# A residual kept turned between four layers, and a second attention whose mask and sum of exponentials are matmuls

## The chip, the cores and the metric

The program runs on one Trainium2 chip, on 8 NeuronCores at once. Each core does its own share of the batch with its own copy of the weights and nothing passes between the cores. The metric is the device time in microseconds of the slowest core.

## The reference

Four layers, each added to the residual x, of 64 sequences of 32 tokens, 256 wide. A core has 8 sequences, that is 256 tokens.

```python
x = x + L0_attn(L0_cond(x))        # gated slot attention, 16 heads of 128, out through Wo
x = x + L0_ffn(L0_cond2(x))        # LoRA MLP, then a ternary MLP (w1, w3, w2)
x = x + L1_attn(L1_cond(x))        # 16 heads of 16, causal softmax, W_dense, b_dense
x = x + L1_ffn(L1_cond2(x))        # one expert per sequence, then an 8-bit MLP

# L1_attn
qkv = h @ W_qkv + b_qkv            # rotary on the first 4 of each head's 16 q and k channels
scores = where(causal, -inf, q @ k.T * 0.25)
out = softmax(scores) @ v
return out @ W_dense + b_dense
```

## The kernel before

The kernel is written in Bass: five instruction streams (SyncE for transfers, GpSimd, TensorE, ScalarE, VectorE), each in a fixed order, with semaphores between them. There is no planner: what stands ahead in a stream goes ahead. Tokens are two groups `g` of 128. The PSUM has 8 banks of 128x512 fp32, `banks[:, n, :]`, and every stage names them anew.

The four stages are `attention0`, `mlp0`, `attention1` and `mlp1`. Each has functions `sync`, `gpsimd`, `tensor`, `scalar` and `vector`, and a stage's function follows the same engine's function of the stage before in that engine's stream.

**The residual.** `xres` holds it as it arrives, 128 tokens on the partitions by 256 channels, for each group. The projections of a stage need it turned, channels on the partitions. So in the kernel before, after each of the first three layers VectorE adds the layer's output out of PSUM to `xres` (L775, L1212, L1566), TensorE turns the four 128x128 blocks (L1065, L1315, L1652), and ScalarE copies them out (L1104, L1442, L1724). An fp32 transpose is one pair of a weight load (PEld in the profile) and a matmul (PE); an fp32 matmul is two such pairs. I call one load with its matmul a pair.

**`attention0`** runs 8 steps. `heads_out` (L506) multiplies by `wo` and accumulates all steps in bank 6, `YS`. `warm` (L118) issues bf16 matmuls on zeros, as many as the constants `WARM_...` say; `WARM_HS` of them stand ahead of the first projections.

**`mlp0`** first makes `xT` in two parts (`xT_hi` by ScalarE L1104, `xT_lo` by VectorE L1183), runs the LoRA MLP (L997) and the ternary MLP (`f_gates` L1045, `f_down` L1057).

**`attention1`** interleaves the attention with `turn_w(0)` to `turn_w(8)` (L1326, L1329, L1333), which turn the weights of the last layer; `w1_high` on ScalarE (L1450) and `w1_low` on VectorE (L1505) take them out of PSUM. Scores use banks 4 to 7, which `turn_w(0)` to `turn_w(3)` have used before, so `scores(0)` waits for four `w1_low`. TensorE's order is turn_x, turn_w(0), turn_w(1), rank (L1340), condition (L1348, L1351), turn_w(2), project_qk of both groups (L1357), project_v (L1363), turn_w(3), turn_qk of both groups (L1374), scores(0) (L1384), turn_w(4), scores(1), turn_w(5), values(0) (L1394), turn_w(6), turn_w(7), turn_o(0) (L1401), values(1), dense(0) (L1407), turn_o(1), turn_w(8), dense(1). `scores(g)` and `values(g)` are 64 fp32 matmuls each on small tiles of the array, so 128 pairs each. Between them VectorE adds the mask (L1538), takes the maximum (L1541), subtracts it (L1543), ScalarE takes the exponential (L1473), VectorE turns it by 32x32 blocks (L1549), sums it (L1552), inverts the sum (L1555) and scales the output (L1560). `turn_e(1)` waits until `values(0)` has read the one buffer `eT`.

**`mlp1`**: turn_x of both groups (L1652), experts(0), experts(1) (L1658, L1662), then per group VectorE's row maximum (L1769 and following), ScalarE's `y_round` (L1728), `turn_y` (L1669), ScalarE's copy (L1724) and `gate_up` (L1676, L1677).

## Time and profile before

| | us |
|---|---|
| median of 3 runs | 234.51 (233.86 to 235.35) |
| the profiled execution, as timed | 233.04 |
| its span, slowest core (core 7) | 231.2 |
| spans of the 8 cores | 225.4 to 231.2 |
| TensorE matmul busy | 202.7 (88%) |
| VectorE busy | 150.3 (65%) |
| ScalarE busy | 95.3 (41%) |
| GpSimd busy | 108.0 (47%) |

Busy shares are over all four stages. Which wait ends last differs from stage to stage, so the rows further down are read stage by stage: the chain of waits, followed back from the last instruction, tells which engine the end is waiting for; the timeline tells what stands around it.

### The profile page before, as it was taken

How to read it: one execution, taken by the hardware profiler on the slowest of the kernel's cores; microseconds unless marked ns; L12 is line 12 of the kernel's file. 1: busy time of each engine (PE TensorE's matmuls, PEld its weight loads, DVE VectorE, ACT ScalarE, POOL GpSimd, SP SyncE). 2: the span in 40 equal slices, each digit the busy share in tenths (PEclk: the TensorE clock that was granted, in tenths of full speed). 3: DMA queues.
4: the chain of work that ended last, by engine and by line, in shares of the span. 5: the costliest groups of instructions: out<-in, count | busy, mean ns of one | idle time of the engine just before them, and what ended most of it. 6: DMA issues, size and time to landing. Idle time of an engine off the chain costs nothing.

```text
span 231.2 us, 5219 instructions; the slowest of 8 cores (225.4 to 231.2 us)
## 1 busy us (share of the span) xinstructions
PE 202.7 (88%) x2140; PEld 156.6 (68%) x2140; DVE 150.3 (65%) x272; ACT 95.3 (41%) x192; POOL 108.0 (47%) x104
## 2 busy tenths in 40 slices
PE   7696979998999999797979789999687899789894
PEld 2375748675878787474655569999586758585652
DVE  0218977886869595969695238996855236873393
ACT  2133523716373645655645113233185314233463
POOL 3223892958587777756486600882344700000000
PEclk9899999999999999999999799999999799859999
DMA  5499998894145005230000047993000000000001
GB/s 146 134 255 305 350 337 298 271 302 200 17 167 181 4 0 184 72 122 0 3 0 3 1 124 250 283 332 117 0 0 0 0 4 0 6 6 0 3 0 45
DMA packets 6327, 26.15 MB, mean 113 GB/s; under 512 B 752, under 2 KB 2752, under 8 KB 4512
## 3 DMA queue, kind: packets, MB, share of 16 engines
q1 hardware_dynamic: 5312, 23.32, 31.1%
q0 software_dynamic: 704, 2.13, 2.7%
q10 hardware_dynamic: 288, 0.37, 0.8%
q8 instruction: 17, 0.28, 0.5%
q14 instruction: 6, 0.05, 0.1%
HBM read 25.55 MB, written 0.26 MB: 112 GB/s over the span
## 4 chain that ended last, share of the span: by engine, by line
PE 54%; DVE 12%; POOL 8%; issue 7%; ACT 4%; POOLq 0%; DVEq 0%; ACTq 0%
PE banks L997 11%; PE banks L421 5%; PE banks L409 5%; PE banks L506 3%; PE banks L118 3%; PE banks L457 3%; PE banks L535 2%; POOL rstd L345 2%; POOL w_lo L320 2%; PE banks L1357 2%; PE banks L1394 2%; POOL es_lo L336 1%; PE banks L478 1%; POOL og L350 1%; DVE og L801 1%
## 5 line engine op out<-in xcount | busy, mean ns | idle before, releaser
L320 POOL TENSOR_TENSOR w_lo<-w_lo_raw,w_hi 128x1024 fp32r<-128x1024 f32 x12 | 29.7, 2480 | 8.8 <-ACT w_hi L611 8.8
L118 PE MATMUL banks<-zeros 128*128 128x512 bf16 x78 | 23.0, 443 | 1.3 <-POOL zeros L305 1.3
L611 ACT ACTIVATE w_hi<-w_lo_raw 128x1024 fp32r<-128x1024 f32 x18 | 18.9, 1050 | 5.7 <-DMA w_lo_raw<-in_w_slices 5.7
L980 POOL DMA_INDIRECT we_own<-in_we,expert_rows x8 | 10.8, 1346 | 15.7 <-DMA w1r<-in_w1i 13.8
L330 POOL TENSOR_TENSOR turned<-turn_x1c,turn_x2s 128x512 f32<-128x512 f32 x7 | 9.1, 1297 | 16.4 <-DVE turn_x2s L743 16.4
L506 PE MATMUL banks<-wo,ogT_s 128*128 128x256 f32 x64 | 16.6, 388 | 0.0
L118 PEld LDWEIGHTS banks<-zeros 128*128 128x128 bf16 x78 | 8.4, 112 | 10.8 <-issue 4.8
L421 PE MATMUL banks<-w_lo_raw,hs_f 128*128 128x512 f32 x32 | 15.2, 595 | 0.0
L766 DVE RECIPROCAL enz<-banks 128x128 f32<-128x128 f32 x16 | 15.0, 943 | 0.0
L409 PE MATMUL banks<-hs_f,w_lo_raw 128*128 128x256 f32 x64 | 14.8, 379 | 0.0
L1646 POOL TENSOR_TENSOR row<-row 128x1 f32<-128x1 f32 x2 | 0.4, 195 | 29.9 <-DVE row L1772 29.9
L603 ACT ACTIVATE ogT_s<-banks,gn_half 128x512 f32<-128x512 f32 x8 | 5.5, 688 | 20.7 <-PE banks L457 20.7
L409 PEld LDWEIGHTS banks<-hs_f,w_lo_raw 128*128 128x128 f32 x64 | 12.0, 190 | 1.8 <-issue 0.3
L506 PEld LDWEIGHTS banks<-wo,ogT_s 128*128 128x128 f32 x64 | 11.6, 197 | 1.6 <-ACT ogT_s L603 0.3
L341 POOL TENSOR_TENSOR exz<-ex,enz 128x256 f32<-128x256 f32 x8 | 5.9, 738 | 11.6 <-ACT ex L641 11.5
L641 ACT ACTIVATE ex<-ok,mn 128x64 f32<-128x64 f32 x32 | 8.5, 337 | 6.8 <-DVE mn L811 6.8
L336 POOL TENSOR_TENSOR es_lo<-es,es_hi 128x256 fp32r<-128x256 f32 x8 | 9.7, 1207 | 2.2 <-ACT es_hi L623 2.1
L997 PE MATMUL banks<-xT_hi,w_hi 128*128 128x256 f32 x36 | 10.3, 287 | 0.3 <-DVE xT_lo L1183 0.3
L409 PE MATMUL banks<-hs_hi,w_hi 128*128 128x256 f32 x32 | 9.1, 285 | 1.3 <-POOL w_lo L320 1.3
L997 PE MATMUL banks<-xT_lo,w_hi 128*128 128x256 f32 x36 | 10.2, 283 | 0.0
L345 POOL TENSOR_TENSOR rstd<-mse,mhalf 128x4 f32<-128x4 f32 x8 | 9.2, 1149 | 2.0 <-DVE mse L794 2.0
L997 PE MATMUL banks<-xT_hi,w_lo 128*128 128x256 f32 x36 | 10.1, 281 | 0.0
(267 smaller groups left out, 594.0 us busy)
## 6 DMA issues: line engine op xcount, KB each, us to landing
w_lo_raw<-in_w_slices SPq DMA_DIRECT2D x12, 1024.0 KB, 9.8
tern_raw<-in_w SPq DMA_DIRECT2D x3, 768.0 KB, 11.5
wo<-in_wo SPq DMA_DIRECT2D x1, 2048.0 KB, 26.2
wo<-in_att_w SPq DMA_DIRECT2D x1, 1536.0 KB, 7.9
w1r<-in_w1i SPq DMA_DIRECT2D x1, 1408.0 KB, 9.0
w_lo_raw<-in_w_slices SPq DMA_DIRECT2D x2, 512.0 KB, 6.3
w2r<-in_w2i SPq DMA_DIRECT2D x1, 704.0 KB, 5.3
wo<-in_att_b SPq DMA_DIRECT2D x1, 512.0 KB, 10.2
```

What stands on the lines that cost most here:

```text
L118: pe.matmul(bank, m.zeros[:, 0:P], m.zeros[:, :], start=True, stop=True)
L320: pool.tensor_tensor(low_part(n, 1), raw(n, 1), high(n, 1).bitcast(F32), ALU.subtract).then_inc(w_low_b, 1)
L330: pool.tensor_tensor(to[:, :, 0, :], x1c, x2s, ALU.subtract)
L336: pool.tensor_tensor(es_lo[:, :], es[:, :], es_hi[:, :].bitcast(F32), ALU.subtract).then_inc(s_second, 1)
L345: pool.tensor_tensor(s.rstd[:, :], s.mse[:, :], s.mhalf[:, :], ALU.pow).then_inc(o_rstd, 1)
L409: x = pe.matmul(banks_of(j)[half][:, p * TOK:(p + 1) * TOK], w[:, slot, at:at + P], h[:, c, :], start=(n == 0), stop=(n == len(terms) - 1))
L421: x = pe.matmul(bank[:, :], h[:, c, toks], w[:, slot, at:at + QW], start=(n == 0), stop=(n == len(terms) - 1))
L506: x = pe.matmul(YS[:, i % G * D:(i % G + 1) * D], ogT_s[:, i % 2, h * P:(h + 1) * P], m.wo[:, i // G * HQ + h, :], start=(i == 0 and h == ...
L611: act.activation(high(n, half), raw(n, half), ACT.Copy).then_inc(w_first, 1)
L766: dve.reciprocal(enz[:, cols], SC[:, SW:2 * SW][:, cols]).then_inc(z_rec, 1)
L980: pool.indirect_dma_start(m.we[:, b, :], None, a["we"], bass.IndirectOffsetOnAxis(ap=m.expert_row[:, b:b + 1], axis=0)).then_inc(experts_i ...
L997: q = pe.matmul(out_, x[n], y[k], start=start and j == 0, stop=stop and j == 2)
```

## The change

What it does, by parts:

- At the start TensorE also puts the turned input into bank 6 by four fp32 matmuls with the identity; `WARM_HS` is 2 and no longer 6.
- `heads_out` and `dense` swap their operands, so that their outputs come out turned: two 128-column matmuls in the place of one 256-column matmul. `f_down` swaps too, with as many matmuls of 256 columns as before.
- After `attention0`, ScalarE reads bank 6 directly; the add L775 and the transposes L1065 are gone. ScalarE also copies bank 6 to `xres`, behind `u_hi`. SyncE and GpSimd wait for the last `heads_out`, no longer for the adds.
- VectorE's last operation of `mlp0` writes `attention1`'s `xT`; turn_x (L1315) and its copy are gone.
- `attention1`: four bf16 matmuls per group with the identity put the mask into the score banks ahead of the scores; the sum of exponentials is a 17th column of the values' product; GpSimd makes the mask and the ones, and no longer adds the bias of `dense` to `xres`; that bias is now added in `y_out`, by two 128x128 operations per group. The groups are staggered in another order, on TensorE, ScalarE and VectorE.
- `mlp1`: `experts` reads the turned residual directly. The transposes back (turn_x) stand behind experts(1), and ScalarE's copy of them stands ahead of the first `y_round`.

The diff, without the renaming of semaphores, the layout of the inputs and what is only moved into other buffers:

```diff
-WARM_FIRST, WARM_HS, WARM_OG, WARM_Y = 15, 6, 8, 4
+WARM_FIRST, WARM_HS, WARM_OG, WARM_Y = 15, 2, 8, 4
...
         q.then_inc(hsT_mm, 1)
+        for g in range(G):
+            for c in range(KD):
+                at = c * TOK + g * P
+                pe.matmul(YS[:, at:at + P], xres[:, g, c * P:(c + 1) * P], ident, start=(g == 0 and c == 0), stop=False)
...
-                x = pe.matmul(YS[:, i % G * D:(i % G + 1) * D], ogT_s[:, i % 2, h * P:(h + 1) * P],
-                              m.wo[:, i // G * HQ + h, :], start=(i == 0 and h == 0), stop=(i == LAST and h == HQ - 1))
+                for c in range(KD):
+                    at = c * TOK + i % G * P
+                    x = pe.matmul(YS[:, at:at + P], m.wo[:, i // G * HQ + h, c * P:(c + 1) * P],
+                                  ogT_s[:, i % 2, h * P:(h + 1) * P], start=False,
+                                  stop=(i == LAST and h == HQ - 1 and c == KD - 1))
             if part[1] == HQ:
...
-        def y_out(g):
-            dve.wait_ge(y_mm, STEPS)
-            dve.tensor_tensor(xres[:, g, :], YS[:, g * D:(g + 1) * D], xres[:, g, :], ALU.add).then_inc(y_add, 1)
...
         last_norm()
-        for g in range(G):
...
-    XB, AD, ZB, YB = [banks[:, n, :] for n in range(4)]
-    GB, UB = [banks[:, n, :] for n in (4, 5)], [banks[:, n, :] for n in (6, 7)]
+    AD, ZB, YB, XB = [banks[:, n, :] for n in (1, 2, 3, 6)]
+    GB, UB = [banks[:, n, :] for n in (4, 5)], [banks[:, n, :] for n in (0, 7)]
+    x_kept = m.xres[:, :, :].rearrange("p g d -> p (g d)")
...
-        sp.wait_ge(l0.y_add, G)
+        sp.wait_ge(l0.y_mm, STEPS)
...
-                for r in range(G):
-                    at = e * TOK + r * P
+                for c in range(KD):
                     for part in range(2):
-                        q = pe.matmul(YB[:, r * D:(r + 1) * D], hT[part][:, k % 2, at:at + P], t2[:, j, :],
-                                      start=(j == 0 and part == 0 and r == 0), stop=(j == HC - 1 and part == 1 and r == G - 1))
+                        q = pe.matmul(YB[:, c * TOK:(c + 1) * TOK], t2[:, j, c * P:(c + 1) * P],
+                                      hT[part][:, k % 2, e * TOK:(e + 1) * TOK],
+                                      start=(j == 0 and part == 0 and c == 0), stop=(j == HC - 1 and part == 1 and c == KD - 1))
             q.then_inc(dn_mm, 1)
 
...
 
-        for g in range(G):
-
-            pe.wait_ge(l0.y_add, g + 1)
-            for c in range(KD):
-                q = pe.transpose(XB[:, c * TOK + g * P:c * TOK + (g + 1) * P], xres[:, g, c * P:(c + 1) * P], ident)
-        q.then_inc(xT_tr, 1)
...
-        act.wait_ge(xT_tr, 1)
+        act.wait_ge(l0.y_mm, STEPS)
         act.activation(flat(xT[0]), XB[:, :], ACT.Copy).then_inc(xT_first, 1)
         act.wait_ge(u_mask, 1)
         act.activation(flat(u_p[0]), flat(um), ACT.Copy).then_inc(u_first, 1)
+        act.activation(x_kept, XB[:, :], ACT.Copy).then_inc(x_out, 1)
...
-        dve.scalar_tensor_tensor(out=flat(xres), in0=YB[:, :], scalar=scl[:, 8:9], in1=flat(xres),
+        dve.wait_ge(x_out, 1)
+        dve.scalar_tensor_tensor(out=flat(m.att.xT), in0=YB[:, :], scalar=scl[:, 8:9], in1=x_kept,
                                  op0=ALU.mult, op1=ALU.add).then_inc(x_add, 1)
...
-        def bias(g):
-            pool.wait_ge(xT_tr, 1)
-            pool.wait_ge(m0.att_in, 32)
-            pool.tensor_tensor(xres[:, g, :], xres[:, g, :], bden, ALU.add).then_inc(b_add, 1)
...
+        pool.tensor_scalar(last.ident_b[:, :], ident, 1.0, None, ALU.mult).then_inc(set_up, 1)
+        pool.tensor_scalar(s.later_b[:, :], m.const("cneg"), 1.0, None, ALU.mult).then_inc(set_up, 1)
+        pool.memset(v[:, :, :, HD:HD + 1], 1.0).then_inc(set_up, 1)
...
+        def project_v(g):
+            for c in range(KD):
+                q = pe.matmul(V[:, g * D:(g + 1) * D], cT[:, c, g * P:(g + 1) * P], wqkv[:, c, 2 * D:3 * D],
+                              start=(c == 0), stop=(c == KD - 1))
...
-                pe.wait_ge(v_ev, 1)
+                pe.wait_ge(qkT_ev, 2)
...
+        def mask(g):
+            pe.wait_ge(set_up, A1_SET["later_b"])
+            pe.wait_ge(s_sub, g)
+            for r in range(4):
+                pe.matmul(S[:, r, :].rearrange("p (a j) -> p a j", a=4), last.ident_b[:, :],
+                          s.later_b[:, :].unsqueeze(1).to_broadcast([P, 4, T]), start=True, stop=False)
...
-            pe.wait_ge(s_cut, g)
             for a_ in range(4):
                 for b in range(BPG):
                     for r in range(4):
                         rows, cols = slice(32 * r, 32 * r + HD), slice(b * T, (b + 1) * T)
                         q = pe.matmul(S[cols, r, a_ * T:(a_ + 1) * T], qT[rows, g, a_, cols], kT[rows, g, a_, cols],
-                                      start=True, stop=True, tile_position=(32 * r, b * T))
+                                      start=False, stop=(a_ == 3), tile_position=(32 * r, b * T))
...
+            pe.wait_ge(set_up, A1_SET["v_ones"])
...
-                    q = pe.matmul(O[g][rows, h * HD:(h + 1) * HD], s.eT[rows, n, :], v[rows, g, h * HD:(h + 1) * HD],
+                    q = pe.matmul(O[g][rows, h, :], s.eT[rows, n, :], v[rows, g, h, :],
...
-            for c in range(KD):
-                q = pe.matmul(Y[g], s.oT[:, c, :], wden[:, c, :], start=(c == 0), stop=(c == KD - 1))
+            for n in range(KD):
+                for c in range(KD):
+                    q = pe.matmul(Y[g][:, n * P:(n + 1) * P], wden[:, c, n * P:(n + 1) * P], s.oT[:, c, :],
+                                  start=(c == 0), stop=(c == KD - 1))
...
-        turn_x()
         turn_w(0)
         turn_w(1)
         rank()
...
         turn_w(2)
         project_qk(0)
         project_qk(1)
-        project_v()
         turn_w(3)
         turn_qk(0)
-        turn_qk(1)
+        project_v(0)
         pe.wait_ge(w_low, 4)
         pe.wait_ge(sw2_ev, 1)
+        mask(0)
         scores(0)
+        project_v(1)
+        turn_qk(1)
+        pe.wait_ge(v_ev, 1)
         turn_w(4)
+        mask(1)
         scores(1)
         turn_w(5)
         values(0)
-        pe.wait_ge(s_cut, 2)
+        pe.wait_ge(s_sub, 2)
...
-        copy(flat(xT[:, :, :]), XT, xT_tr, 1, xT_ev)
...
         qk_out(1)
         soft(0)
         w1_high(4)
+        soft(1)
         w1_high(5)
-        soft(1)
...
-            dve.wait_ge(v_mm, 1)
-            dve.tensor_tensor(v[:, :, :], V.rearrange("p (g d) -> p g d", g=G),
-                              bqkv[:, 2 * D:3 * D].unsqueeze(1).to_broadcast([P, G, D]), ALU.add).then_inc(v_ev, 1)
+            dve.wait_ge(v_mm, G)
+            dve.tensor_tensor(v[:, :, :, 0:HD], V.rearrange("p (g h d) -> p g h d", g=G, d=HD),
+                              heads(bqkv[:, 2 * D:3 * D]).unsqueeze(1).to_broadcast([P, G, NH, HD]), ALU.add).then_inc(v_ev, 1)
...
-            dve.tensor_tensor(s.s[:, :, :].rearrange("p (r a) j -> p r a j", r=4), S[:, :, 0:4 * T].rearrange("p r (a j) -> p r a j", a=4),
-                              m.const("cneg").unsqueeze(1).unsqueeze(1).to_broadcast([P, 4, 4, T]), ALU.add).then_inc(s_cut, 1)
-            dve.wait_ge(s_cut, g + 1)
-            link(m, dve, dve.tensor_reduce(s.mx[:, :], s.s[:, :, :], AX.X, ALU.max))
+            by_bank = s.mx[:, :].rearrange("p (r a) -> p r a", r=4)
+            dve.tensor_reduce(by_bank, s_heads, AX.X, ALU.max).then_inc(s_max, 1)
+            dve.wait_ge(s_max, g + 1)
             dve.wait_ge(s_exp, g)
-            dve.tensor_tensor(s.sh[:, :, :], s.s[:, :, :], s.mx[:, :].unsqueeze(2).to_broadcast([P, NH, T]),
-                              ALU.subtract).then_inc(s_sub, 1)
+            dve.tensor_tensor(s.sh[:, :, :].rearrange("p (r a) j -> p r a j", r=4), s_heads,
+                              by_bank.unsqueeze(3).to_broadcast([P, 4, 4, T]), ALU.subtract).then_inc(s_sub, 1)
 
...
-        def total(g):
-            dve.tensor_reduce(s.sm[:, :], s.ex[:, :, :], AX.X, ALU.add).then_inc(s_sum, 1)
-            dve.wait_ge(s_sum, g + 1)
-
-            link(m, dve, dve.reciprocal(s.rs[:, :].rearrange("p (a b) -> p b a", b=4), s.sm[:, :].rearrange("p (b a) -> p b a", b=4)))
...
+            link(m, dve, dve.reciprocal(s.rs[:, :], O[g][:, :, HD]))
...
             dve.wait_ge(y_mm, g + 1)
-            dve.wait_ge(b_add, g + 1)
-            dve.tensor_tensor(xres[:, g, :], Y[g], xres[:, g, :], ALU.add).then_inc(y_add, 1)
+            for c in range(KD):
+                dve.scalar_tensor_tensor(out=last.xT[:, g, c, :], in0=Y[g][:, c * P:(c + 1) * P], scalar=bden[:, c:c + 1],
+                                         in1=xT[:, c, g * P:(g + 1) * P], op0=ALU.add, op1=ALU.add).then_inc(y_add, 1)
...
         qk_out(0)
         qk_out(1)
-        v_out()
         w1_low(2)
         w1_low(3)
         soft(0)
+        v_out()
         turn_e(0)
         soft(1)
-        total(0)
         w1_low(4)
         o_out(0)
+        turn_e(1)
         w1_low(5)
-        turn_e(1)
-        total(1)
         o_out(1)
         y_out(0)
         y_out(1)
...
+    XR = banks[:, 5, :]
...
+        def turn_x():
+            for g in range(G):
+                for c in range(KD):
+                    at = g * D + c * P
+                    q = pe.transpose(XR[:, at:at + P], xT[:, g, c, :], ident)
+            q.then_inc(x_tr, 1)
 
         def experts(g):
-            pe.wait_ge(xT_ev, g + 1)
+            pe.wait_ge(a1.y_add, KD * (g + 1))
...
-        turn_x(0)
-        turn_x(1)
         experts(0)
         experts(1)
+        turn_x()
...
+        pe.wait_ge(x_ev, 1)
...
-        for g in range(G):
-            copy(xT[:, g, :, :], XY[g], xT_tr, g, xT_ev)
+        act.wait_ge(x_tr, 1)
+        act.activation(xres[:, :, :].rearrange("p g d -> p (g d)"), XR, ACT.Copy).then_inc(x_ev, 1)
```

## Rows read from the trace of the kernel before

**Rows 1.** The page: the span, and the transfers that carry instructions.

```profile
span 231.2 us, 5219 instructions; the slowest of 8 cores (225.4 to 231.2 us)
...
q8 instruction: 17, 0.28, 0.5%
```

**Rows 2.** Chain of waits (start, length in us, engine, output, line), end of attention0.

```profile
133.65 0.43 DVE xres L775
134.13 0.78 PE banks L1065 x4
134.93 0.61 ACT xT_hi L1104
```

**Rows 3.** Chain of waits, from mlp0 into attention1.

```profile
179.41 0.76 DVE xres L1212
180.22 1.11 PE banks L1315 x4
181.34 1.71 PE banks L1326 x8
```

**Rows 4.** Timeline (start, length of the group, [idle before]), the start of the program.

```profile
8.95 1.75 PE L379 MATMUL banks<-bd,xres 128*128 128x128 f32 x8 [2.00 <-DVE bd L722]
...
10.49 2.54 PE L118 MATMUL banks<-zeros 128*128 128x512 bf16 x6
```

**Rows 5.** Chain of waits, heads_out in a steady step of attention0.

```profile
76.62 0.87 PE banks L506 x4
```

**Rows 6.** Timeline of attention1 ahead of the scores, and the first exponential.

```profile
192.86 0.69 DVE L1532 TENSOR_TENSOR v<-banks,wo 128x512 f32<-128x512 f32 x1 [0.18 <-PE banks L1363]
192.99 1.78 PEld L1374 LDWEIGHTS banks<-pack,qk 128*128 128x128 f32 x16
...
194.13 0.68 DVE L1505 TENSOR_TENSOR w_lo<-banks,w_hi 128x512 fp32r<-128x512 f32 x1
...
198.62 0.63 ACT L1473 ACTIVATE ex<-sh 128x512 f32<-128x512 f32 x1 [2.77 <-DVE sh L1543]
```

**Rows 7.** Timeline of attention1, TensorE through scores and values, VectorE's mask.

```profile
195.13 1.28 PE L1384 MATMUL banks<-kT,qT 16*32 16x32 f32 x128
...
196.45 0.69 DVE L1538 TENSOR_TENSOR s<-banks,pack 128x512 f32<-128x512 f32 x1 [1.64 <-PE banks L1384]
...
197.28 0.91 PE L1384 MATMUL banks<-kT,qT 16*32 16x32 f32 x85 [0.30 <-DVE s L1538]
...
199.53 0.57 PE L1384 MATMUL banks<-kT,qT 16*32 16x32 f32 x43 [1.34 <-issue]
...
200.99 1.27 PE L1394 MATMUL banks<-v,eT 32*32 32x16 f32 x80
...
202.99 0.83 PE L1394 MATMUL banks<-v,eT 32*32 32x16 f32 x48 [0.73 <-issue]
...
206.08 1.68 PE L1394 MATMUL banks<-v,eT 32*32 32x16 f32 x128
```

**Rows 8.** The same stretch on core 6, TensorE alone.

```profile
193.98 0.64 PE L1384 MATMUL banks<-kT,qT 16*32 16x32 f32 x43 [1.20 <-issue]
...
197.44 0.84 PE L1394 MATMUL banks<-v,eT 32*32 32x16 f32 x48 [0.36 <-issue]
```

**Rows 9.** Chain of waits, from dense(1) to gate_up.

```profile
209.57 1.15 PE banks L1407 x4
210.74 0.44 DVE xres L1566
...
211.66 0.31 PE banks L1658
...
213.04 0.43 DVE row L1769
...
213.88 0.48 ACT y L1728
...
215.38 0.50 PE banks L1676
```

**Rows 10.** Stretches: us, busy time and count by engine, granted clock, transfers.

```profile
180.00:183.00 3.00, 2.78 (x13) 2.78 (x14) 0.17 (x1) 1.19 (x2) 2.67 (x6) 0.50 0.00 0
...
204.00:207.00 3.00, 3.00 (x78) 2.67 (x80) 2.42 (x6) 1.35 (x4) 0.00 (x0) 0.50 0.02 5
...
213.00:216.00 3.00, 2.31 (x22) 1.23 (x23) 1.58 (x8) 1.22 (x3) 0.39 (x2) 1.00 0.00 0
...
216.00:219.00 3.00, 3.00 (x17) 2.54 (x16) 0.78 (x1) 1.36 (x3) 0.00 (x0) 1.00 0.02 5
```

More of the change, by code:

```diff
@@ L1082, in tensor @@
         bias_part(0, 1)
-        pe.matmul(XB[:, 0:4], m.ones[:, :], m.sums[:, :], start=True, stop=True).then_inc(tern_sum, 1)
+        pe.matmul(YB[:, 0:4], m.ones[:, :], m.sums[:, :], start=True, stop=True).then_inc(tern_sum, 1)
         gates(1)
@@ L1304, in gpsimd @@
         pool.memset(last.hb[:, :, I1:], 0.0).then_inc(set_up, 1)
-        pool.tensor_scalar(last.ident_b[:, :], ident, 1.0, None, ALU.mult).then_inc(set_up, 1)
         low = slice(last.LOW, last.BR)
-        pool.wait_ge(set_up, A1_SET["ident_b"])
+        pool.wait_ge(set_up, A1_SET["hb_pads"])
         pool.tensor_tensor(last.be_s[low, :], m.be_raw[low, :], last.be_s[low, :].bitcast(F32), ALU.subtract).then_inc(set_up, 1)
     def tensor(pe):
-        def turn_x():
-            pe.wait_ge(m0.x_add, 1)
-            for c in range(KD):
-                for g in range(G):
-                    q = pe.transpose(XT[:, c * TOK + g * P:c * TOK + (g + 1) * P], xres[:, g, c * P:(c + 1) * P], ident)
-            q.then_inc(xT_tr, 1)
         def turn_w(n):
@@ L1358, in project_qk @@
             q.then_inc(qk_mm, 1)
-        def project_v():
-            for g in range(G):
-                for c in range(KD):
-                    q = pe.matmul(V[:, g * D:(g + 1) * D], cT[:, c, g * P:(g + 1) * P], wqkv[:, c, 2 * D:3 * D],
-                                  start=(c == 0), stop=(c == KD - 1))
+        def project_v(g):
+            for c in range(KD):
+                q = pe.matmul(V[:, g * D:(g + 1) * D], cT[:, c, g * P:(g + 1) * P], wqkv[:, c, 2 * D:3 * D],
+                              start=(c == 0), stop=(c == KD - 1))
             q.then_inc(v_mm, 1)
@@ L1648, in tensor @@
     def tensor(pe):
-        def turn_x(g):
-            pe.wait_ge(a1.y_add, g + 1)
-            for c in range(KD):
-                q = pe.transpose(XY[g][:, c * P:(c + 1) * P], xres[:, g, c * P:(c + 1) * P], ident)
-            q.then_inc(xT_tr, 1)
+        def turn_x():
[4 more added lines that the diff above has]
+            q.then_inc(x_tr, 1)
         def experts(g):
-            pe.wait_ge(xT_ev, g + 1)
+            pe.wait_ge(a1.y_add, KD * (g + 1))
             hot = hot_t[:, g * BPG:(g + 1) * BPG, :].rearrange("e b t -> e (b t)")
```

74 lines of the change are left out of this document (36 added, 38 removed).

## Prediction, before the kernel was changed

> **What bounds the kernel now.** I read the page first: span 231.2 us on core 7, cores from 225.4 to 231.2 [rows 1]. TensorE is busy for most of it, so the question at each edit is whether TensorE is late because of its own work or because of a hand-over. The chain of waits answers that. It passes through three hand-overs of the residual: one behind `attention0` [rows 2], one behind `mlp0` [rows 3], one behind `attention1` [rows 9]. At each of them TensorE has nothing to do while VectorE adds, then turns, and ScalarE copies. Next I read the timeline of the second attention. There TensorE's 512 pairs of scores and values take from 195.13 to 206.08 + 1.68 = 207.76 [rows 7], 12.6 us. Twice in there it stands still with "issue" as the reason: 1.34 us after the 85th pair of `scores(1)` and 0.73 us after the 80th of `values(0)` [rows 7]. On core 6 the same two stops stand at the same pairs, 1.20 and 0.36 us long [rows 8]. Last I read the stretches for the granted clock: 0.50, that is 1.2 GHz, in 180 to 183 and in 204 to 207; 1.00, that is 2.4 GHz, in 213 to 219 [rows 10].
>
> **The stops, because the forecast hangs on them.** Between the two stops TensorE issues 43 pairs of `scores(1)`, 5 of `turn_w(5)` (counted in the code: three transposes and one fp32 matmul) and 80 of `values(0)`: 128 pairs, 256 instructions. The page has 17 instruction transfers with 0.28 MB, 16.5 KB each [rows 1], which fits 256 instructions of 64 bytes. The stream comes in blocks, and the next one is not there. How fast can blocks come? From the end of one stop to the end of the next: 202.99 - 199.53 = 3.46 us on core 7 [rows 7], 197.44 - 193.98 = 3.46 us on core 6 [rows 8]. The same number at stops of different length says that a block cannot be entered sooner than 3.46 us after the block before it was entered. A full-speed tile pair takes about 0.01 us (1.28 us for 128), so a block of tile pairs alone is through in 1.3 us and then waits. The Trainium skill, page "Runtime: NRT & Kernel Launch", section "Instruction fetch mechanics", says that instructions are refilled in 16 KiB blocks of 256 and that the crossing is mostly hidden. The trace agrees on the size; that it is hidden here it contradicts, by 1.34 us.
>
> **Part 1, start and attention0: 0.** Four fp32 matmuls of 128 columns are 8 pairs, as many as L379 issues in 1.75 us; four warm-up matmuls less are 4 x 2.54/6 = 1.7 us [rows 4]. `heads_out` for two heads was 4 pairs of 256 columns in 0.87 us [rows 5]; it becomes 8 pairs of 128. What a pair of 128 columns costs with a weight load each, `turn_qk` tells: 16 pairs in 1.78 us, 0.11 each [rows 6]. So 8 x 0.11 = 0.88, no change. Bounds: 0.107 (0.87/8) below, and 0.19 us above, by the recorded length of one load; I take 0.11, as those 16 loads run back to back.
>
> **Part 2, into mlp0: -1.3.** ScalarE now starts when `heads_out` ends, where VectorE's add started: 134.93 - 133.65 = 1.28 us gone [rows 2]. The loads of the last layer's weights and GpSimd's gathers start with that event too, about 0.8 us earlier. ScalarE's new copy to `xres` stands behind `u_hi`, where ScalarE is idle. In the rest of `mlp0` the count and the width of TensorE's matmuls are the same, so the gain is carried on.
>
> **Part 3, into attention1: -1.3.** TensorE waited 180.22 - 179.41 = 0.8 us for L1212 and then turned x. Now it turns weights at once and finds `xT` ready. Gone are 0.8 and turn_x: 1.11 us, of which about 0.45 is work at full speed (4 x 0.11) [rows 3, 6]. I take 1.3; the bounds are 0.8 and 1.9.
>
> **Part 4, scores(0) earlier by another 0.4.** VectorE's `v_out` (192.86 to 193.55) leaves the queue ahead of the `w1_low` that frees the score banks, -0.7 [rows 6]. The four mask matmuls come in, each one pair of 128 bf16 columns, at most 0.11: +0.3 to 0.4. The trace has no bf16 matmul with such a broadcast operand; 0 and 0.9 (double) bound it. So `scores(0)` starts 1.7 us sooner, at 193.4 in the profile's clock if part 2 is left out.
>
> **Part 5, softmax.** Without the mask's add VectorE has one operation of 0.69 less ahead of each exponential [rows 7]; subtraction ends at 196.3. But ScalarE now has the two copies of `turn_qk(1)` ahead of the first exponential, 2 x 0.6 us, until about 197.3. The exponential starts there and not at 198.62 [rows 6]: -1.3. `scores(1)` stands behind project_v(1), turn_qk(1), `v_out`, turn_w(4) and the mask, and starts at about 197.9; its stop has moved away, so it is through at 199.2 (before: 199.53 + 0.57 = 200.1 [rows 7]).
>
> **Part 6, where the blocks now end: most of that is given back.** Count pairs from the start of `scores(0)`. Before, a block ended after pair 89 of it (128 pairs ahead of the first stop: 85, 4 of turn_w(4), 39). The change adds pairs ahead of that: +8 residual, -4 warm-ups, +64 in `heads_out`, -4 and -4 transposes, -4 and -8 for the part of project_v and turn_qk that moved behind, +4 masks: +52. The block's end moves to 89 - 52 = 37. With the new order the next ones fall 128 apart: at pair 17 of `scores(1)`, pair 12 of `values(0)`, the start of `values(1)`, and the start of `dense(0)` (a few pairs sooner for waits that are instructions of their own). Entered: at 193.8; 197.9 (197.3 would be allowed, no stop); 197.9 + 3.5 = 201.4, a stop of about 1.3 us in `values(0)`; 204.9; 208.3, a stop of over 1 us between `values(1)` and `dense(0)`. Before, the last crossing lay in `values(1)` and no block ended in the dense part. From 208.3: `dense(0)` 0.9, turn_o(1) and its copy 0.75, and `dense(1)` starts at 210.05 where it started at 209.57 [rows 9]: +0.5. Parts 3 to 5 are used up, and 0.5 more. The reciprocal that is now behind `values` (about 0.3) is hidden by the same stop.
>
> **Part 7, into mlp1: +0.5.** Two opposite terms. `experts(0)` can follow `dense(1)`'s issue (0.9 us) where it waited for add, transpose and copy: 211.66 - 209.57 = 2.09 [rows 9], so -1.2. But ScalarE's first work in `mlp1` is now the copy of turn_x, which stands behind experts(1). Before, `y_round` started at 213.88, 2.22 us after `experts(0)` [rows 9]. After: two experts 2.6, four transposes 0.45, hand-over 0.2, copy 0.6: 3.85. That is +1.6, and `turn_y`, the next copy and `gate_up` wait behind it. The two 128-column operations of `y_out` in the place of one (0.44) are hidden behind experts(0). Net +0.4 to +0.5.
>
> **Sum.** -1.3 (part 2), +0.5 (parts 3 to 6 at `dense(1)`), +0.5 (part 7): -0.3 us. The profiled execution took 233.04 for its span of 231.2 and would take 232.7. The runs shown have their median 1.5 us above that execution; on it the forecast is 234.2 us.
>
> **Rivals.**
>
> *The blocks don't bind, or bind elsewhere.* For it: the count rests on code, and a few dozen pairs or another lead of the fetch would move the stops off the path. Then the path is `values(0)` 199.9 to 201.5, turn_w(6), turn_w(7), `values(1)` 203.6 to 205.3, `dense(1)` at 207.3: -2.2 against 209.57, and with parts 2 and 7 -3.0, giving 231.5. Against it: the 3.46 us on two cores. The page named above would have it so, as it calls the crossing mostly hidden. Chance 0.30.
>
> *The clock.* In `mlp1` TensorE will idle through most of 3 us (the stop ahead of `dense(0)`, `dense(1)`'s wait, then `y_round`), where 213 to 216 was busy 2.31 of 3 us and the clock stayed at 2.4 GHz [rows 10]. If it drops to 1.2 GHz ahead of `gate_up`, 3 us of it [rows 10] cost about 1.5 more: 235.9. Against it: the drop of 180 to 183 may vanish on some cores, since TensorE's wait of 0.8 there is gone. Chance 0.12.
>
> *The weight loads bind in heads_out (the other side).* If a pair of 128 columns in the swapped form takes 0.19 and not 0.11, two heads take 1.5 and not 0.87, +1.3 us a step. In the middle of `attention0` the chain runs through `heads_out`, as in [rows 5], so four of the eight steps would pay: +5, 239. It decides from 0.15 us a pair on. Against it: the 16 loads in 1.78 us [rows 6]. Chance 0.06.
>
> *The forecast's case* has 0.52, with its own range of 233.0 to 235.5: part 3 by 0.5 either way, part 4 by 0.5, one stop more or less by 0.7.
>
> **How the numbers follow.** The range takes in the first two rivals' times and leaves out the third: 231.3 to 236.2. About 1% is what a measurement of this kernel can tell from no change: below 232.2 is faster, above 236.9 slower. Faster: nearly all of the first rival, 0.28, and 0.02 of the rest. Slower: the third, 0.06, and the tails of the clock and of the forecast's case, 0.05. Same: 0.59.
>
> **What would show it.** Right: ScalarE's L1104 within 0.1 us of the end of `heads_out`; no idle of TensorE between `f_down` and turn_w(0); stops with "issue" early in `values(0)` and around `dense(0)`, releases 3.46 us apart; the first `y_round` about 3.9 us after `experts(0)`; `heads_out` at 0.11 us a pair. Wrong: no stops, or stops at other pairs; `dense(1)` starting 3 us sooner after `f_down` than now; `gate_up` at 1.2 GHz.

## The result, and the profile after

| | before | after |
|---|---|---|
| first comparison, median of 4 runs each, us | 234.93 (233.86 to 238.49) | 237.01 (235.76 to 238.58) |
| ratio, 95% interval | | 1.0108 (1.0058 to 1.0158) |
| the same two kernels again on one chip, 23 and 12 runs, us | 235.32 | 235.69 |
| ratio, 95% interval | | 1.0009 (0.9974 to 1.0045) |

The first comparison makes the changed kernel slower by 1.1%: 237.01 us lies above the predicted range, which ended at 236.2. The longer one, taken later, finds no difference that can be measured. Some executions run slower, at a lower clock on one half of the cores; ratios leave these out, and one kernel further down has only medians.

The page of the changed kernel. It is to be held against [rows 1].

```profile
span 234.0 us, 5365 instructions; the slowest of 8 cores (227.2 to 234.0 us)
...
PE 202.9 (87%) x2216; PEld 163.1 (70%) x2216; DVE 147.6 (63%) x268; ACT 94.6 (40%) x191; POOL 107.0 (46%) x104
...
q8 instruction: 18, 0.29, 0.5%
...
PE 53%; DVE 13%; POOL 8%; issue 7%; ACT 4%; POOLq 0%; DVEq 0%
```

One more block of instructions is fetched. "issue" has 7% of the chain, as it had before, so the page alone doesn't tell what the stops cost. The chain of waits of the changed kernel, core 7, from heads_out into `mlp0`:

```profile
64.35 0.89 PE banks L512 x8
...
133.55 2.31 PE banks L512 x16
135.86 0.02 issue
135.88 0.61 ACT xT_hi L1099
136.49 0.02 issue
136.51 0.70 DVE xT_lo L1179
```

ScalarE starts 0.02 us after the last `heads_out`; add and transposes of [rows 2] are gone. Eight pairs of 128 columns take 0.89 us, against 0.87 in [rows 5]. The timeline of TensorE through the scores and values, same core (to [rows 7]):

```profile
193.50 1.29 PE L1375 MATMUL banks<-kT,qT 16*32 16x32 f32 x128
...
197.71 1.29 PE L1375 MATMUL banks<-kT,qT 16*32 16x32 f32 x128
...
199.63 0.29 PE L1386 MATMUL banks<-v,eT 32*32 32x17 f32 x11
...
200.88 1.16 PE L1386 MATMUL banks<-v,eT 32*32 32x17 f32 x117 [0.96 <-issue]
...
203.49 0.20 PE L1386 MATMUL banks<-v,eT 32*32 32x17 f32 x1 [0.18 <-DVE eT L1543]
...
204.33 1.25 PE L1386 MATMUL banks<-v,eT 32*32 32x17 f32 x127 [0.65 <-issue]
...
205.51 0.38 PE L1400 MATMUL banks<-oT,wo 128*128 128x128 f32 x1
...
207.79 1.86 PE L1400 MATMUL banks<-oT,wo 128*128 128x128 f32 x7 [1.90 <-issue]
```

Three stops of TensorE with "issue" as the reason: after pair 11 of `values(0)`, after pair 1 of `values(1)`, after pair 1 of `dense(0)`. They end at 200.88, 204.33 and 207.79: 3.45 and 3.46 us apart, the spacing read from the kernel before. The chain of waits behind them, same core (to [rows 9]):

```profile
210.93 1.76 PE banks L1400 x8
212.69 0.47 PE banks L1649
213.16 1.00 PE banks L1653 x16
214.16 0.31 PE banks L1649
214.47 1.00 PE banks L1653 x16
215.47 0.60 PE banks L1643 x4
216.10 0.60 ACT xres L1745
216.70 0.38 ACT y L1719
```

`dense(1)` takes 1.76 us for 8 pairs, because the clock is down (0.50 in the rows below; in [rows 9] `dense(1)` took 1.15 us at the full clock). And the copy of the residual (L1745) stands ahead of `y_round` (L1719). The clock, by stretches of core 7 (columns as in [rows 10]):

```profile
166.00:168.00 2.00, 0.95 (x6) 0.74 (x6) 1.97 (x3) 0.60 (x1) 0.00 (x0) 1.00 0.00 0
168.00:170.00 2.00, 1.57 (x8) 1.57 (x9) 0.38 (x1) 0.00 (x0) 0.00 (x0) 0.66 0.00 0
170.00:171.00 1.00, 1.00 (x6) 1.00 (x6) 0.00 (x0) 0.60 (x2) 0.00 (x0) 0.50 0.00 0
...
175.00:182.00 7.00, 5.30 (x45) 5.06 (x43) 4.00 (x6) 3.96 (x9) 2.84 (x7) 1.00 0.01 2
...
203.00:206.00 3.00, 2.06 (x132) 1.51 (x131) 1.40 (x5) 1.20 (x4) 0.00 (x0) 1.00 0.02 5
206.00:209.00 3.00, 1.21 (x5) 1.21 (x6) 0.36 (x1) 0.00 (x0) 0.00 (x0) 0.53 0.00 0
209.00:212.00 3.00, 3.00 (x16) 2.92 (x15) 0.61 (x2) 0.98 (x2) 0.00 (x0) 0.50 0.02 5
```

From 180 on, where [rows 10] had 0.50, the clock is now 1.00 (the row from 175 to 182). Instead it is at 1.2 GHz from 168.6 on, in the ternary MLP, right behind a wait ahead of the first `f_gates`; and again from 206 on, in the long stop. That wait is not new, though. The first `f_gates` in the kernel before and in the changed one, core 7 of each:

```profile
167.48 0.39 PE L1045 MATMUL banks<-zT_hi,tern 128*128 128x256 f32 x1 [1.48 <-DVE zT_lo L1207]
...
168.43 0.44 PE L1046 MATMUL banks<-zT_hi,tern 128*128 128x256 f32 x1 [1.49 <-DVE zT_lo L1203]
```

On one core `mlp0` lost time at an earlier place. Core 2 of the changed kernel: VectorE waits for a weight transfer in front of an operation that TensorE needs:

```profile
143.98 0.69 DVE L1169 TENSOR_REDUCE am<-w1r 128x2 f32<-128x512 f32 x1 [3.81 <-DMA w1r<-in_w1i]
...
145.32 0.38 PE L998 MATMUL banks<-hT_hi,w_hi 128*128 128x256 f32 x1 [2.71 <-DVE hT_lo L1144]
```

The stages, as means over the 8 cores of each trace, between the starts of named instructions: `mlp0` from its first matmul to its last add on VectorE; `attention1` and the experts from there to the first `gate_up`; the last column from there to the end. "Stops" is the sum of TensorE's idle times of over 0.2 us with "issue" as the reason, between that add and `gate_up`.

| kernel | last heads_out to xT_hi | mlp0 | to gate_up | stops in it | gate_up to end | ratio to before (95%) |
|---|---|---|---|---|---|---|
| before | 3.51 | 43.14 | 35.89 | 1.86 | 15.87 | 1 |
| `b_again`, before once more | 3.77 | 43.33 | 36.71 | 2.10 | 15.85 | 1.0016 (0.998 to 1.0053) |
| after | 2.34 | 44.36 | 37.13 | 3.61 | 16.20 | 1.0108 (1.0058 to 1.0158) |
| `a_again`, after once more | 2.52 | 43.71 | 36.89 | 3.28 | 16.73 | 1.0009 (0.9974 to 1.0045) |
| `a_copy_late` | 2.21 | 43.87 | 35.80 | 2.76 | 15.88 | 0.994 (0.9901 to 0.9978) |
| `a_shift76` | 2.28 | 43.50 | 35.19 | 1.47 | 17.69 | 0.9943 (0.9899 to 0.9988) |
| `a_late_shift` | 2.77 | 43.69 | 32.85 | 1.41 | 15.90 | 0.9825 (0.976 to 0.9889) |
| `a_fill` | 2.32 | 44.16 | 32.67 | 1.64 | 15.86 | 0.9847 (0.9789 to 0.9905) |
| `b_shift76` | 3.58 | 43.68 | 39.85 | 3.34 | 15.94 | 1.0152 (1.0097 to 1.0207) |
| `b_direct0` | 2.26 | 43.84 | 36.31 | 2.03 | 15.85 | 0.9962 (0.9925 to 1.0) |
| `a_late_12` | 2.30 | 44.24 | 36.41 | 4.00 | 15.85 | none; 239.57 beside 237.27 us |
| `a_late_44` | 2.46 | 43.96 | 34.86 | 2.58 | 15.85 | 1.0025 (0.9969 to 1.008) |
| `a_late_108` | 2.38 | 44.30 | 33.12 | 1.65 | 15.91 | 0.9846 (0.9733 to 0.996) |

### The profile page after: what moved, and what is told of

It is laid out like the page before. It is cut to its first block, busy times and chain, and to the rows that moved or that the text cites. A ratio compares the mean times of both kernels' runs of the same rounds, so it can differ in the third digit from the quotient of the medians.

```text
span 234.0 us, 5365 instructions; the slowest of 8 cores (227.2 to 234.0 us)
## 1 busy us (share of the span) xinstructions
PE 202.9 (87%) x2216; PEld 163.1 (70%) x2216; DVE 147.6 (63%) x268; ACT 94.6 (40%) x191; POOL 107.0 (46%) x104
## 4 chain that ended last, share of the span: by engine, by line
PE 53%; DVE 13%; POOL 8%; issue 7%; ACT 4%; POOLq 0%; DVEq 0%
PE banks L998 10%; PE banks L425 5%; PE banks L413 5%; PE banks L512 3%; PE banks L118 3%; PE banks L461 3%; PE banks L542 2%; POOL rstd L345 2%; POOL w_lo L320 2%; PE banks L1046 2%; PE banks L1400 2%; PE banks L1343 2%; POOL es_lo L336 1%; PE banks L482 1%; POOL og L350 1%
## 5 line engine op out<-in xcount | busy, mean ns | idle before, releaser
L118 PE MATMUL banks<-zeros 128*128 128x512 bf16 x74 | 20.5, 421 | 1.3 <-POOL zeros L305 1.3
L618 ACT ACTIVATE w_hi<-w_lo_raw 128x1024 fp32r<-128x1024 f32 x18 | 18.8, 1048 | 5.9 <-DMA w_lo_raw<-in_w_slices 5.9
L512 PE MATMUL banks<-ogT_s,wo 128*128 128x128 f32 x128 | 17.2, 282 | 0.0
L512 PEld LDWEIGHTS banks<-ogT_s,wo 128*128 128x128 f32 x128 | 16.2, 199 | 0.5 <-ACT ogT_s L610 0.3
L118 PEld LDWEIGHTS banks<-zeros 128*128 128x128 bf16 x74 | 7.6, 107 | 9.2 <-issue 2.9
L413 PE MATMUL banks<-hs_hi,w_hi 128*128 128x256 f32 x32 | 10.3, 321 | 3.7 <-POOL w_lo L320 3.7
```

What stands on the lines that cost most here:

```text
L118: pe.matmul(bank, m.zeros[:, 0:P], m.zeros[:, :], start=True, stop=True)
L413: x = pe.matmul(banks_of(j)[half][:, p * TOK:(p + 1) * TOK], w[:, slot, at:at + P], h[:, c, :], start=(n == 0), stop=(n == len(terms) - 1))
L512: x = pe.matmul(YS[:, at:at + P], m.wo[:, i // G * HQ + h, c * P:(c + 1) * P], ogT_s[:, i % 2, h * P:(h + 1) * P], start=False, stop=(i == ...
L618: act.activation(high(n, half), raw(n, half), ACT.Copy).then_inc(w_first, 1)
```

## The experiments

The theory is that the change gives up what it gains at three places, to the ends of instruction blocks in the second attention, to ScalarE's copy ahead of `y_round`, and to the granted clock. Rivals: the new `heads_out` and the new order are themselves slower; or tiny matmuls added at the start help for another reason than that they move the block ends.

### The copy moved back

```diff
-        act.wait_ge(x_tr, 1)
-        act.activation(xres[:, :, :].rearrange("p g d -> p (g d)"), XR, ACT.Copy).then_inc(x_ev, 1)
         for g in range(G):
             y_round(g)
+            if g == LAST_G:
+                act.wait_ge(x_tr, 1)
+                act.activation(xres[:, :, :].rearrange("p g d -> p (g d)"), XR, ACT.Copy).then_inc(x_ev, 1)
             copy(yqT[:, g, :, :], XY[g], y_tr, g, yT_ev, bias=-RND)
```

> The changed kernel, but ScalarE's copy of the residual turned back stands behind the second y_round and no longer ahead of the first. Theory (the copy holds up the last layer): in the changed kernel the first y_round starts 3.98 us after the first expert matmul (3.82 the least of the eight cores), before it was 2.29; here it should be back at 2.3 to 2.4 on every core, and the time 1.3 to 1.7 us under the changed kernel, about 235.5 where that has 237.0. Rival (the copy is hidden anyway, the time went elsewhere): within 0.5 us of the changed kernel.

Ratio 0.994, beside 1.0009 for the changed kernel, as expected. From `experts(0)` to the first `y_round` it takes 2.44 us on the mean (2.3 on six cores, 2.85 and 2.87 on two), where the changed kernel takes 3.98 and the one before 2.29. Behind `gate_up` no core loses time to the clock (15.88; the changed kernel 16.20 and 16.73). The copy costs 1.5 us by standing there, and 0.3 to 0.9 more by the clock on the mean of the cores.

### The block ends moved

`small` issues n fp32 matmuls on zeros, 32x32 by 16, two pairs each, while TensorE waits for its first input.

```diff
+def small(pe, m, bank, n):
+    z = m.zeros[:, :].bitcast(F32)
+    for k in range(n):
+        rows = slice(k % 4 * T, (k % 4 + 1) * T)
+        pe.matmul(bank[rows, 0:16], z[rows, 0:T], z[rows, 0:16], start=True, stop=True, tile_position=(k % 4 * T, k % 4 * T))
...
         warm(pe, m, OO, WARM_FIRST)
+        small(pe, m, OO, 38)
```

> The changed kernel with 38 tiny fp32 matmuls on zeros (76 pairs of a weight load and a matmul, results unused) put where TensorE waits for its first input, so that they cost nothing there. They move each end of an instruction block 76 pairs toward the front of the program, that is to where the kernel before had it: from pair 37 to pair 89 of scores(0). Theory (blocks of 256 instructions, none entered sooner than 3.46 us after the one before): the stops move from values(0) pair 11, values(1) pair 1 and dense(0) pair 1 to about values(0) pair 60 and values(1) pair 50; the 1.9 us stop in dense(0) is gone, and dense(0) starts 1.3 to 1.7 us sooner after scores(0); the time falls by 1 to 1.7 us. Rival (the stops are waits for data that the profile doesn't name): they stay at the same matmuls and the time stays within 0.5 us.

Ratio 0.9943, a gain within what was expected. The timeline of core 7 of `a_shift76`, TensorE:

```profile
192.90 0.71 PE L1395 MATMUL banks<-v,eT 32*32 32x17 f32 x63
...
195.38 1.06 PE L1395 MATMUL banks<-v,eT 32*32 32x17 f32 x65 [1.77 <-issue]
...
198.69 1.91 PE L1395 MATMUL banks<-v,eT 32*32 32x17 f32 x128
...
200.53 2.07 PE L1409 MATMUL banks<-oT,wo 128*128 128x128 f32 x8
```

The stop stands after pair 63, where 11 + 128 - 76 puts it, and there is none in `dense`. The second stop that was foreseen, at pair 50 of `values(1)`, isn't there: TensorE comes to it later than a block needs, and one core alone has 0.34 us in `values(1)`. The time from the first `values(0)` to `experts(0)` falls from 13.37 to 11.58 us. But part comes back: from `gate_up` on it takes 17.69 us, where the changed kernel takes 16.20 and the one before 15.87, and all 8 cores are longer there (17.2 to 17.6 us on six, 18.8 and 18.9 on two, where the granted clock stays at 0.81 to the end). With the copy still ahead of `y_round`, TensorE is busy 1.99 of 3 us just ahead of it, then the clock is down. The stretches of core 7 of `a_shift76`:

```profile
209.00:212.00 3.00, 1.99 (x9) 1.50 (x10) 0.00 (x0) 1.14 (x4) 0.01 (x1) 0.90 0.02 5
212.00:215.00 3.00, 3.00 (x10) 2.61 (x10) 0.67 (x1) 1.39 (x3) 0.00 (x0) 0.53 0.00 0
```

### Both edits

> Both edits on the changed kernel: the copy behind the second y_round, and the 76 tiny pairs at the start. Theory: the gains add, 2.5 to 3.2 us under the changed kernel, 233.8 to 234.5, level with or just under the kernel before. Rival: only one of the two lies on the path, 1.5 us under the changed kernel.

Ratio 0.9825, where the two alone give 0.6% each. That is more than the sum, and more than was expected (233.8 to 234.5 us; the median is 232.29). The trace shows why: without the copy, the clock stays up behind `gate_up` (15.90). The stage from the add to `gate_up` takes 32.85 us, 3.0 less than before and 4.3 less than after. One stop is left in `values(0)` on most cores. This kernel computes the reference and is faster than the one before.

### The two kernels again, and the tiny pairs in the kernel before

> The kernel before, unchanged, for a second trace of all eight cores. Theory (the 1.2 us that the first layer's MLP lost on the mean of the cores, with the clock at 1.2 GHz on five cores around 163 to 168 us, is a matter of where a clock change falls, not of the edit): here too some cores show 1.2 GHz between 160 and 172 us and take more than 11.95 us from f_gates to the last add. Rival (the edit brought the drop): none of the eight cores shows it, as in the first trace. Time within 0.3% of the kernel before.

> The changed kernel once more, unchanged, beside the others on one chip. Theory (two losses only, the copy and the stops): about 3.0 to 3.5 us over the kernel with both edits, so 1.007 to 1.013 of the kernel before. Rival (the first ratio of 1.011 belonged to that chip or those runs): within 0.5% of the kernel before.

`b_again` gives 1.0016, as expected of the time. But no core of it is at 1.2 GHz between 160 and 172 us, so the theory that the drop in `mlp0` falls there in the kernel before too did not hold, and its rival, that the edit brought it, did. `a_again` gives 1.0009, where the theory said 1.007 to 1.013; here too the rival held: part of the first ratio belonged to that chip or those runs.

Of the 2.8 us by which the cores of the first trace after ended later than those before (mean 231.51 against 228.70), 1.2 us were there already at the last `heads_out`: the first full projection (`hs_hi` times `w_hi`) starts at 17.47 against 17.00, and from there it is 112.65 against 111.91. `b_again` itself has 17.66 and 112.26, 1.0 us more than the first trace of the same kernel. So four tenths of the first gap lie where two traces of one kernel differ nearly as much.

> The kernel before, with the same 76 tiny pairs in TensorE's first wait, nothing else. They move the end of a block from pair 89 of scores(0) to pair 13, and so the next ones to pair 9 of scores(1), pair 4 of values(0), turn_w(6), and pair 122 of values(1). Theory (the place of the blocks alone costs time): stops of 1.3, 1.2 and over 1 us there, entries 3.46 us apart, values(1) ends 1 to 1.6 us later after scores(0) than in the kernel before, time +0.4 to +0.7% (236.3 to 237.0 if that has 235.4). Rival (the changed kernel's order of work causes its stops): no change in time, stops at the matmuls where they were.

Ratio 1.0152: the same pairs that gain 0.66% in the changed kernel lose 1.5% in the one before, so they don't help by being there. The loss is over twice what was expected (0.4 to 0.7%). TensorE on core 7 of `b_shift76`:

```profile
200.20 1.21 PE L1393 MATMUL banks<-kT,qT 16*32 16x32 f32 x119 [1.05 <-issue]
...
203.66 1.89 PE L1403 MATMUL banks<-v,eT 32*32 32x16 f32 x124 [1.38 <-issue]
...
207.11 1.11 PE L1342 MATMUL banks<-pack,w2r 128*128 128x128 f32 x4 [0.52 <-issue]
```

Three stops in place of two, 3.46 and 3.45 us apart on this core, at the pairs that were foreseen. And the clock stays down from 203 to 215, by the stretches of the same core:

```profile
203.00:206.00 3.00, 2.34 (x127) 2.31 (x128) 2.57 (x6) 0.63 (x1) 0.00 (x0) 0.50 0.02 5
...
206.00:209.00 3.00, 2.48 (x41) 1.75 (x43) 2.12 (x6) 0.85 (x2) 0.00 (x0) 0.50 0.02 5
209.00:212.00 3.00, 2.90 (x115) 2.58 (x108) 0.42 (x1) 0.69 (x3) 0.00 (x0) 0.50 0.02 5
212.00:215.00 3.00, 3.00 (x12) 2.45 (x11) 0.42 (x1) 0.98 (x2) 0.00 (x0) 0.50 0.00 0
```

The stage to `gate_up` is 3.6 us longer than the mean of the two traces of before (39.85 against 36.30). The stops explain 1.4 of it (3.34 against 1.98); for the rest, 2.2, there is the clock: between the add and `gate_up` a core is at 1.2 GHz for 17.5 us on the mean, where it is so for 10.7 and 12.4 in the two traces of before. The expectation had only counted stops.

### The first hand-over alone

Only bank 6, the swapped `heads_out` and ScalarE reading it directly are taken into the kernel before, with 64 tiny pairs, so that the block ends stay near their places. The output of the first attention is left out of `xres`, and so out of the result.

```diff
-WARM_FIRST, WARM_HS, WARM_OG, WARM_Y = 15, 6, 8, 4
+WARM_FIRST, WARM_HS, WARM_OG, WARM_Y = 15, 2, 8, 4
...
-        def y_out(g):
-            dve.wait_ge(y_mm, STEPS)
-            dve.tensor_tensor(xres[:, g, :], YS[:, g * D:(g + 1) * D], xres[:, g, :], ALU.add).then_inc(y_add, 1)
...
-        act.wait_ge(xT_tr, 1)
+        act.wait_ge(l0.y_mm, STEPS)
```

> The kernel before with the first hand-over alone changed: residual put into bank 6 at the start, heads_out swapped, ScalarE reading bank 6, four warm-ups fewer; the three other layers as before. 64 tiny pairs at the start bring the ends of the blocks back to where the kernel before has them. The first attention's output is not added to xres, so the output is not the reference's; no timing hangs on the values. Theory (part 2 of the forecast: -1.3, and the start and heads_out at no cost): the first projection to the last step of attention0 within 0.2 us of the kernel before, from the last heads_out to xT_hi 2.1 us at full clock (3.3 before), the time 0.9 to 1.3 us under the kernel before. Rival (the swapped heads_out or the residual at the start costs attention0 what it lost): 0.3 us or more of it in the steps of attention0, and the time not under the kernel before.

Ratio 0.9962 (0.9925 to 1.0), 0.9 us, with an interval that just reaches no change. The hand-over is 1.4 us shorter (2.26 against 3.51 and 3.77), but `mlp0` takes 43.84 us where before took 43.14 and 43.33: five of its eight cores drop to 1.2 GHz at the gates of the ternary MLP, and three of these again at the start of the next stage, with turn_x still there. From the first `heads_out` to the last it takes 68.17 us where nothing disturbs it, against 68.05 before. That rules out the rival of a `heads_out` slower by more than 0.12 us, and shows that the drop in `mlp0` needs no other part of the change than this hand-over.

### The gap ahead of the gates filled

```diff
-        small(pe, m, OO, 38)
+        small(pe, m, OO, 32)
...
         q.then_inc(z_mm, 1)
+        warm(pe, m, YB, 12)
```

> The changed kernel with both edits (copy behind the second y_round, blocks moved), and 12 warm-up matmuls on zeros in TensorE's wait for the turned low part ahead of f_gates; 64 tiny pairs at the start, so that the blocks end as with both edits. In 11 of 32 cores traced so far with the change's first hand-over the clock went to 1.2 GHz right there. Theory (that costs those cores 0.6 to 1.9 us in the last MLP steps of layer 1, and the slowest core sets the time): no core at 1.2 GHz between 160 and 175 us, f_gates and the last add 31.2 + 11.95 us after the first matmul of mlp0 on all eight, and the time 0.3 to 1 us under the kernel with both edits (0.9825 of before). Rival (the slowest core is set elsewhere): no drop there, time the same as with both edits.

The start is `a_late_shift`, with both edits. Ratio 0.9847, not to be told from 0.9825; the gain of 0.3 to 1 us that was expected did not come. TensorE goes without a gap into the gates, core 7 of `a_fill`:

```profile
161.81 2.76 PE L118 MATMUL banks<-zeros 128*128 128x512 bf16 x12
164.23 0.47 PE L1055 MATMUL banks<-zT_hi,tern 128*128 128x256 f32 x1
```

The clock is 1.00 on all eight cores from 158 to 184. But the 12 matmuls outlast the wait: from the first matmul of `mlp0` to the first `f_gates` is 31.94 us at least, where every other kernel has 31.18. `mlp0` takes 44.16. The filling costs each core about 0.85 us, as much as the drop costs a core that has it (0.5 to 1.0 us). A shorter one wasn't tried.

What this shows of the cause is less than it seems. The wait of 1.48 to 1.49 us is there on all cores of every other kernel. With the old hand-over the drop follows it on 1 of 24 cores (core 7 of `b_shift76`), with the new one on 24 of 72, and `a_late_12` below has it on none of 8 without any filling. So no drop came where the wait was filled, but the wait alone doesn't make one.

### Other numbers of tiny pairs

`a_late_shift` with 12, 44 and 108 tiny pairs in the place of 76.

```diff
-        small(pe, m, OO, 38)
+        small(pe, m, OO, 6)      # 22 and 54 in the other two
```

> ScalarE's copy to xres late, and 12 tiny pairs on zeros in TensorE's first wait. Block theory: the stop that stood after pair 11 of values(0) moves 12 pairs forward, to about pair 0 of values(0) (perhaps the last of the fp32 matmuls ahead of it); the next one falls about 11 pairs before the end of values(0)'s 128, and one about 11 pairs before the end of values(1); releases stay 3.46 us apart. Nothing is gained beyond the late copy: after the last release there are only 11 pairs (0.1 us) ahead of dense(0) that were ahead of it before. Ratio 0.994, between 0.989 and 0.998. Rival (the tiny pairs help by being there, as work on a cold engine or as a shift of the start): some gain between 0.994 and 0.9825.

The stops are the longest of all (4.00 us on the mean): at the start of `values(0)` and after pair 117 of `values(1)`, as foreseen, and one ten pairs later than foreseen. TensorE, core 7 of `a_late_12`:

```profile
203.18 1.23 PE L1395 MATMUL banks<-v,eT 32*32 32x17 f32 x127 [1.14 <-issue]
206.60 0.18 PE L1395 MATMUL banks<-v,eT 32*32 32x17 f32 x1 [2.19 <-issue]
```

The second line shown is the one that was put 10 pairs too early: between `values(0)` and `values(1)` lie ten other pairs, which that sum forgot. The medians are 239.57 and 237.27 us, a loss of about 1% where 0.6% gain was expected. The stops are not all of it: `mlp0` takes 44.24 us here, as VectorE waits 0.8 to 2.1 us for the transfer of `w1r`.

> The same with 44 tiny pairs. Block theory: the end that stood after pair 11 of values(0) falls 33 pairs before values(0), that is in the last fifth of scores(1), and the following ones after pair 95 of values(0), pair 85 of values(1) and in the experts. Stop of about 1.5 us in values(0) after pair 95, at most a short one in values(1), none in the dense part: as much gained as with 76 pairs, ratio 0.984, between 0.979 and 0.989. Rival (gain in proportion to the count of tiny pairs): 44/76 of the way from 0.994 to 0.9825, 0.987; the trace tells them apart by the pairs at which the stops stand.

Ratio 1.0025, and 0.984 was expected. The stop after pair 95 of `values(0)` is there, 1.3 to 1.9 us. What was missed is one block earlier. Core 3 of `a_late_44`:

```profile
193.08 0.33 PE L1384 MATMUL banks<-kT,qT 16*32 16x32 f32 x6 [1.58 <-issue]
...
199.91 0.34 PE L1384 MATMUL banks<-kT,qT 16*32 16x32 f32 x27 [0.35 <-issue]
...
203.73 0.63 PE L1395 MATMUL banks<-v,eT 32*32 32x17 f32 x33 [1.87 <-issue]
```

Four of the eight cores stop 6 pairs ahead of the end of `scores(0)`, 1.2 to 1.6 us long, and then lose the clock; the other four don't. The metric is the slowest core, and those are the slow ones (233.2 to 235.0 us against 226.8 to 229.3). Why only four stop isn't settled. The expectation failed, and so did its rival of a gain in proportion (0.987).

> The same with 108 tiny pairs. Block theory: block ends after about pair 37 of scores(1), pair 31 of values(0), pair 21 of values(1) and 21 pairs after the start of dense(0), that is in dense(1). Stops of about 1.5 us in values(0), up to 0.8 in values(1), and a short one (0 to 0.5 us) ahead of or in dense(1). Somewhat worse than 76 pairs: ratio 0.986, between 0.981 and 0.992. Rival (more tiny pairs, more gain): 0.9825 or less, 0.978 in proportion.

Ratio 0.9846 as expected; stops of 1.65 us in all. More pairs did not gain more, and the order by count (12 a loss, 44 none, 76 and 108 a gain) is the order of the stops, 4.00, 2.58, 1.41 and 1.65 us, but for the last two, whose ratios can't be told apart.

## Why the prediction was wrong, step by step

**The sum.** Forecast -0.3 us; measured +2.1 us (2.08 between the medians) in the first comparison and +0.4 in the longer one. By stages, on the mean of the cores, the first trace after stands to the first before as follows: 1.2 us more up to the last `heads_out`, hand-over -1.17, `mlp0` +1.22, to `gate_up` +1.24, behind it +0.33. The second traces give +0.8, -1.25, +0.38, +0.18 and +0.88. That the longer comparison lies near the forecast is luck in part: it had `mlp0` at 0, and the clock at `gate_up` only as a rival. The steps that failed are in parts 2 and 7.

**Part 1, nothing: right as far as can be told.** 0.89 us against 0.87 for two heads in `heads_out`; 0.111 us a pair, where 0.11 was taken. The rival on the other side, weight loads that bind, is out. The 1.2 us more up to the last `heads_out` are not explained by this part: `b_direct0` has the same edits there and stands at 17.06 and 112.29, where `b_again`, without them, has 17.66 and 112.26.

**Part 2, -1.3: the place was right, and one step failed.** The hand-over became 1.17 us shorter. "So the gain is carried on" did not hold: `mlp0` took 1.22 us more, in two halves. From the first `f_gates` to the last add it is +0.59: five of eight cores run the gates at 1.2 GHz, behind TensorE's wait for `zT_lo`. `b_direct0`, with this part alone, has +0.50 there. The prediction had looked for such drops in `mlp1` alone. Ahead of the gates it is +0.62, of which core 2 alone makes 0.56: 4.48 us, by VectorE's wait for the `w1r` transfer (3.81 us) and 3.5 us at 1.2 GHz behind it. The prediction had said that the loads start about 0.8 us earlier; but `mlp0` starts 1.3 earlier, so they are issued 0.96 us ahead of its first matmul and no longer 1.46, on every core, and VectorE's wait in front of that operation went from 0.3 to 1.4 us on the mean. How often that reaches TensorE differs from trace to trace: it loses 0.03 and 0.22 us ahead of the gates in the two traces of before, 0.65 and 0.24 in those of after.

**Parts 3 and 4, -1.3 and -0.4: right in kind, too small.** From the last add to `scores(0)` it takes 12.14 us, on every core the same; before it took 15.19 on the mean, so -3.05, where 1.7 was forecast. Of that, 0.9 belongs to the clock drop of [rows 10], which is gone (the least of before, on cores without it, is 14.28: -2.14). The clock rival had named this vanishing as what speaks against it. It vanished here and came up one stage earlier.

**Parts 5 and 6, the softmax and the stops: the places were right, the sum was not.** The exponential was to start 3.9 us after `scores(0)` and starts 3.80 after it; `scores(1)` was to start 4.5 us after it and starts after 4.21. Forecast ends at pair 12 of `values(0)`, the start of `values(1)` and the start of `dense(0)`; measured after pairs 11, 1 and 1. Forecast lengths 1.3 us in `values(0)` and over 1 ahead of `dense(0)`; measured 0.96 and 1.90. The Trainium skill, page "Runtime: NRT & Kernel Launch", section "Instruction fetch mechanics", has blocks of 256 instructions, and the distances agree (117 pairs of values, 10 others and 1 are 128 pairs); it calls the crossing mostly hidden, and these traces show up to 2.46 us of it (core 5 of `a_late_12`). From the add to `dense(1)` the forecast was +0.5; it came to -0.16 (29.82 against 29.98 us), since parts 3 and 4 gave more; in the second traces to -0.7 (29.97 against 30.66).

**Part 7, +0.5: this term was mis-sized.** From `dense(1)` to `gate_up` it is +1.38 (7.30 against 5.92 us; in the second traces +0.87). The copy's share was right: +1.69 from `experts(0)` to `y_round`, +1.6 forecast. The other share was not: `experts(0)` was to start 1.2 us sooner behind `dense(1)`, for 0.9 us of issue, and started 0.31 sooner, as `dense(1)` ran at 1.2 GHz and took 1.76 us. The clock went down in the stop ahead of `dense(0)` that part 6 had forecast; the step took the full-speed time all the same.

**The clock rival** (0.12) holds in part: two of eight cores drop around `gate_up` in the first trace, five in `a_again`, all eight in `a_shift76`, none where the copy is late. A core that drops takes 17.2 us and not 15.9 from there, where 1.5 more was said. By its own terms that rival gives 234.2 + 1.5 = 235.7, not 235.9.

**The range.** It was built from rows of one trace and had nothing for what two traces of one kernel differ by. The first comparison had 1.2 us more up to the last `heads_out`, which no experiment ties to the change, and +1.2 of `mlp0`; without either of them it would have ended inside 236.2.

What stays open: why a core drops to 1.2 GHz at the gates and its neighbour doesn't, after the same work and the same wait; how much of the later `w1r` is the change's; and why four cores stop in `scores(0)` of `a_late_44`.

## What to carry to other kernels

Where TensorE runs streams of tiny matmuls, count its instructions: 128 pairs of 0.01 us are through in 1.3 us, but the next block came 3.4 us or more after the last. Adding or removing work anywhere ahead moves these stops, and 76 tiny pairs in an idle wait were worth -0.7% in one version and +1.5% in the other. So a change is to be judged with the block ends placed anew, and an added copy is to be looked at for what it lets the clock do behind it.
